# Last node chunk through Wm and its counts in the closing stage of a two-layer graph kernel

## The edit

One chunk instead of two is kept for the closing stage (`last_c = self.C - 1`). That chunk's `x2` is multiplied by Wm first, the product is split in three bf16 parts, and the closing stage adds counts times these parts to `acc` times Wm in the same PSUM bank; its counts are loaded into SBUF in the middle of the kernel. `acc` times Wm of the first six slabs is computed before the closing stage, each in a bank of its own. The last eight steps of the group loop take three node stages in each third of a step, the steps after it one. After the loop, blocks and `run_add`s are spread over the thirds of a step; the last group's `adds` and `segments` stand ahead of other work. The squares of a slab are one ScalarE instruction, VectorE sums them, ScalarE's root takes 1/D and eps, and GpSimd does the scaling. The check matmuls (`verdict`) come after the third slab.

```diff
-LAST = 2
+EARLY_P = 6
@@ Plan
     def ticks(self, g):
-        return 2 if g >= self.G - 16 else 1
+        if g >= self.G:
+            return 1
+        return 3 if g >= self.G - 8 else 2 if g >= self.G - 16 else 1
...
-        last_c = self.C - LAST
+        last_c = self.C - 1
...
+    def thirds(self, g):
+        todo = self.blocks.get(g, [])
+        old = self.ended_in(g - 1)
+        add_at = {r: POS * i // len(old) for i, r in enumerate(old)}
+        out, at = [[] for _ in range(POS)], 0
+        for i, (r, u, k) in enumerate(todo):
+            at = max(at, POS * i // len(todo), add_at.get(self.before.get(r), 0))
+            out[at].append((r, u, k))
+        return out, [[r for r in old if add_at[r] == p] for p in range(POS)]
@@ ScalarE
+                if k == 16 and last:
+                    act.wait_ge(l_P, 1)
+                    nc.scalar.copy(parts[0:r, 0, t0, :], psT[0:r, 0:D]).then_inc(S["p0"], 1)
...
-                for t in range(n):
-                    ins = nc.scalar.activation(junk[0:r, (s % 2) * 4 + t, :], ys[s][0:r, t, :], ACT.Square,
-                                               accum_out=st2[0:r, s % 2, 0, t:t + 1])
-                ins.then_inc(T["sq"], 1)
+                nc.scalar.activation(squared[s % 2][0:r, 0:n, :], ys[s][0:r, 0:n, :], ACT.Square).then_inc(T["sq"], 1)
@@ VectorE
-            for g in range(STEPS):
+            for g in range(G):
+                if g == G - 1:
+                    adds(g)
                 for r in adds_in.get(g, []):
                     run_add(r)
...
+            for g in range(G, STEPS):
+                if g == G:
+                    sums(G - 1, bases_now[G - 1])
+                for p in range(POS):
+                    for c, k in plan.due.get((g, p), []):
+                        stage(0, c, k)
+                    for r in plan.thirds(g)[1][p]:
+                        run_add(r)
...
-                nc.vector.tensor_scalar(st2[0:r, s % 2, 1, 0:n_], st2[0:r, s % 2, 0, 0:n_], 1.0 / D, EPS, ALU.mult,
-                                        ALU.add).then_inc(T["v"], 1)
+                nc.vector.tensor_reduce(st2[0:r, s % 4, 0, 0:n_], squared[s % 2][0:r, 0:n_, :], axis=AX,
+                                        op=ALU.add).then_inc(T["v"], 1)
...
             def slabs(k):
-                for s in range(SL + 3):
-                    if s < SL and k == 0:
-                        run_add(plan.final[s])
-                    if 0 <= s - 1 < SL:
-                        rows_in(k, s - 1)
-                    if 0 <= s - 2 < SL:
-                        variance(k, s - 2)
-                    if 0 <= s - 3 < SL:
-                        scale(k, s - 3)
+                for s in range(SL + 2):
+                    if s < SL:
+                        rows_in(k, s)
+                    if 0 <= s - 1 < SL:
+                        variance(k, s - 1)
+                    if 0 <= s - 2 < SL:
+                        inverse(k, s - 2)
+                    if k == 0 and s == 3:
+                        verdict(marks[0])
@@ GpSimd
+            def scales(k):
+                for s in range(SL):
+                    n, r = slab_blocks(s)
+                    pool.wait_ge(T["rs"], k * SL + s + 1)
+                    nc.gpsimd.tensor_mul(ys[s][0:r, 0:n, :], ys[s][0:r, 0:n, :],
+                                         st2[0:r, s % 4, 3, 0:n].unsqueeze(2).broadcast_to([r, n, D])).then_inc(T["o"], 1)
@@ TensorE
                 if k == 16:
                     pe.wait_ge(S["x2c"], i + 1)
+                    if v == 0 and c == C - 1:
+                        pe.wait_ge(s_acc, G)
+                        nc.tensor.matmul(psT[0:r, 0:D], aT[:, 0, 0:r], Wm_sb[:, :], start=True, stop=True).then_inc(l_P, 1)
...
+            def from_last(s):
...
+                for t in range(n):
+                    for i in range(3):
+                        ins = nc.tensor.matmul(bank[0:r, t * D:(t + 1) * D],
+                                               last_counts[0:LAST_R, s * SLAB + t * P:s * SLAB + t * P + r],
+                                               parts[0:LAST_R, i, LAST_T, :], start=False,
+                                               stop=t == n - 1 and i == 2, skip_group_check=True)
+                ins.then_inc(T["w"], 1)
...
+            for s in range(SL):
+                from_last(s)
+                if s >= 1 and s - 1 + EARLY_P < SL:
+                    products(s - 1 + EARLY_P)
+                if s == 2:
+                    verdict()
```

More of the change, by code:

```diff
@@ L112, in nodes_at @@
         for c in range(self.C):
-            while slots[nxt] < (self.done[c] + 1, int(self.ticks(self.done[c] + 1) > 1)):
+            first = self.done[c] + 1
+            while slots[nxt] < (first, int(self.ticks(first) > 1)):
                 nxt += 1
@@ L161, in dense_at @@
         g, spare = 0, 0.0
-        last_c = self.C - LAST
-        self.bank = []
+        last_c = self.C - 1
+        self.bank, self.before = [], {}
         ended = [-1] * BANKS
@@ L180, in dense_at @@
                     self.bank.append(turn % n)
+                    same = [i for i, k in enumerate(self.bank[:-1]) if k == turn % n]
+                    self.before[len(self.runs)] = same[-1] if same else None
                     cur = self.start(slab, best, left)
@@ L188, in dense_at, with ended_in @@
             g += 1
-        self.final = {}
         self.tail = max(g, self.last_node + 1, self.G)
[L191 to L195, removed]
-        assert not left
+        left -= {(s, last_c) for s in range(self.SL)}
+        assert not left
+    def thirds(self, g):
[7 more added lines that the diff above has]
+        return out, [[r for r in old if add_at[r] == p] for p in range(POS)]
+    def ended_in(self, g):
+        last = {}
+        for step in self.blocks:
+            for r, u, k in self.blocks[step]:
+                last[r] = max(last.get(r, 0), step)
+        return sorted(r for r in last if last[r] == g)
     def start(self, slab, cs, left):
@@ L337, in program @@
         st = sb("st", [P, 8, 4])
-        st2 = sb("st2", [P, 2, 4, 4])
-        junk = win[:, 0, 0:8 * D // TW, :].rearrange("p b t -> p (b t)").rearrange("p (k d) -> p k d", d=D)
+        st2 = sb("st2", [P, 4, 4, 4])
+        last_counts = win[:, :, :, :].rearrange("p s b t -> p (s b t)")[:, 0:PAIRS * PD]
+        squared = [hT, aT]
+        eps_col = sb("eps_col", [P, 1])
         viol = sb("viol", [P, 4])
@@ L426, in program @@
         t_out = sem("t_out")
+        l_cnt = sem("l_cnt")
+        l_P = sem("l_P")
         f_chk = sem("f_chk")
@@ L503, in program @@
                 unit_step[u_] = g_
-        for s_ in range(SL):
-            for r_, u_, k_ in plan.blocks["final", s_]:
-                unit_step[u_] = STEPS + s_
         UNITS = len(plan.units)
@@ L521, in program @@
         run_banks = [psD, psC[0], psC[1]]
-        tail_banks = run_banks + [psT]
         seen = {}
         for r_ in range(len(plan.runs)):
-            k_ = (r_ - plan.final[0]) % 4 if r_ >= plan.final[0] else plan.bank[r_]
-            bank_of[r_] = tail_banks[k_]
+            k_ = plan.bank[r_]
+            bank_of[r_] = run_banks[k_]
             before_in_bank[r_] = seen.get(k_)
@@ L539, in program @@
             last_unit[r_] = u_
+        run_of_slab = {}
+        for r_, (s_, _c) in enumerate(plan.runs):
+            run_of_slab[s_] = r_
+        RUNS = len(plan.runs)
+        tail_banks = [psI, psM[0], psM[1], psC[0], psC[1], psD]
+        product_in = {}
+        last_in_bank = {bank_of[r_].name: r_ for r_ in range(RUNS)}
+        for s_ in range(EARLY_P):
+            at_ = max(G + 1, run_step[run_of_slab[s_]] + 2, max(product_in, default=0))
+            if tail_banks[s_].name in last_in_bank:
+                at_ = max(at_, run_step[last_in_bank[tail_banks[s_].name]] + 2)
+            product_in.setdefault(at_, []).append(s_)
+        LAST_T, LAST_N = plan.chunks[C - 1]
+        LAST_R = plan.rows(LAST_T)
+        assert LAST_N == 1 and SLAB * (SL - 1) == LAST_T * P
         adds_in = {}
@@ L618, in load_slab, with load_last_counts @@
                              slab_rows(y_dram, s)).then_inc(t_y[max(0, s - EARLY + 1)], 16)
+            def load_last_counts(q):
+                a, b = q * PAIRS // 4, (q + 1) * PAIRS // 4
+                if q == 0:
+                    sp.wait_ge(c_dup, -(-CG // 4))
+                    for k in range(2):
+                        sp.wait_ge(c_st[k], 16 * len(range(k, PAIRS, 2)))
+                sp.dma_start(last_counts[0:LAST_R, a * PD:b * PD].rearrange("p (g f) -> p g f", f=PD),
+                             counts[a:b, 0:LAST_R, LAST_T * PD:(LAST_T + 1) * PD].rearrange("g p f -> p g f")
+                             ).then_inc(l_cnt, 16)
+            counts_end = plan.cg_step[-1] + 6
             x_at = {}
@@ L644, in _ @@
                     store_y(c)
+                if g in range(counts_end, counts_end + 8, 2):
+                    load_last_counts((g - counts_end) // 2)
```

(146 more changed lines are left out.)

2 lines of the change are left out of this document (removed).

## The computation

```python
msg  = relu(x[src] + edge_attr @ We.T + be)
aggr = segment_sum(msg, dst)                       # layer 0
h    = (1 + eps) * x + aggr
h    = relu(bn(h @ W1.T + b1)) @ W2.T + b2
h    = relu(layer_norm(h) * ln_g + ln_b + x)
x2   = layer_norm(x + h)
y    = segment_sum((x2[src]) @ Wm, dst) + x2 @ Wself   # layer 1
out  = layer_norm(x2 + y)
```

## Where the time went without the edit

| | |
|---|---|
| time, median of 3 runs | 2126.01 us (2124.59 to 2130.15) |
| profiled execution: its own time, its span | 2124.34 us, 2122.6 us |
| busy: PE, DVE, ACT, POOL | 81%, 59%, 45%, 73% |
| chain that ended last: POOL, issue, PE, DVE | 52%, 19%, 15%, 12% |
| closing stage, `products` L1667 | PE 13.2 us, 98 matmuls; eight of a slab take 1.06 us |
| closing stage, `rows_in` L1356 | DVE 8.2 us for 12 slabs, 690 to 691 ns each |
| stretch 2084 to 2094 us | PE busy 10.00 us, clock 0.83 |
| stretch 2094 to 2113 us | PE 18.85, DVE 18.44, ACT 11.67, POOL 0.00 us; clock 1.00 |
| stretch 2113 to 2123 us | PE 0.47, DVE 4.16, ACT 2.66 us |

### Profiler output for the unedited kernel

The page is one execution under the profiler, slowest core; times in us unless marked ns, Lnnn a source line. Parts: engine busy times, 40 slices in busy tenths (PEclk is TensorE's granted clock), DMA queues, the critical chain, the costliest instruction groups (busy, mean ns, idle before and its releaser), DMA issues.

```text
span 2122.6 us, 39127 instructions
## 1 busy us (share of the span) xinstructions
PE 1721.6 (81%) x14357; PEld 1349.3 (64%) x14357; DVE 1261.1 (59%) x1969; ACT 959.2 (45%) x2107; POOL 1558.2 (73%) x1642
## 2 busy tenths in 40 slices
PE   5578777778877878889888888999888897878786
PEld 4466666666766666767666766666565666655554
DVE  6658776776776676786677777343233333333357
ACT  3256565555555555655555555333223222323323
POOL 7777777777777777777777777777777777777760
PEclk9689899999999999999999999999989999989988
DMA  7546566556655656666766757676657656756665
GB/s 229 173 133 210 177 185 188 165 187 192 205 171 175 185 174 209 203 197 209 213 196 196 237 185 220 203 212 198 200 149 205 194 171 178 181 156 169 181 162 139
DMA packets 382052, 398.81 MB, mean 188 GB/s; under 512 B 176830, under 2 KB 316090, under 8 KB 381218
## 3 DMA queue, kind: packets, MB, share of 16 engines
q1 hardware_dynamic: 313186, 208.47, 34.0%
q0 software_dynamic: 52544, 108.57, 19.4%
q10 hardware_dynamic: 16128, 79.21, 9.6%
HBM read 306.54 MB, written 89.55 MB: 187 GB/s over the span
## 4 chain that ended last, share of the span: by engine, by line
POOL 52%; issue 19%; PE 15%; DVE 12%; DMA 1%; DVEq 0%; ACT 0%; SPq 0%; ACTq 0%; POOLq 0%
POOL xg L718 51%; DVE lr L1200 4%; PE psD L1582 4%; PE psM L1459 3%; PE psC L1516 3%; DVE lr L1198 3%; PE psT L1449 2%; PE psC L1582 1%; DMA xg<-x_plus_be,src_all 1%; DVE acc L1214 1%; DVE hot L1025 1%; DVE parts_r L1059 1%; POOL lr L750 1%; DMA ea<-in_edge_attr 1%; PE psT L1480 1%
## 5 line engine op out<-in xcount | busy, mean ns | idle before, releaser
L718 POOL DMA_INDIRECT xg<-x_plus_be,src_all x1568 | 1493.5, 952 | 477.9 <-issue 476.7
L1459 PE MATMUL psM<-WeT,eaT 128*128 128x128 f32 x3232 | 488.1, 299 | 151.5 <-DVE xg L1180 147.3
L1459 PEld LDWEIGHTS psM<-WeT,eaT 128*128 128x128 f32 x3232 | 439.7, 210 | 188.2 <-issue 159.5
L1180 DVE TENSOR_TENSOR xg<-psM,xg 128x512 f32<-128x512 f32 x404 | 259.4, 683 | 362.8 <-DMA xg<-x_plus_be,src_all 362.1
L831 ACT CAST cb_r<-psC 128x392 f16<-128x392 f32 x784 | 356.9, 494 | 251.7 <-PE psC L1516 244.9
L1516 PE MATMUL psC<-lr 128*128 128x196 f16 x3136 | 367.9, 256 | 124.5 <-DVE lr L1200 122.3
L801 ACT COPY eaT<-psT 128x512 f32<-128x512 f32 x404 | 237.0, 587 | 335.5 <-PE psT L1449 329.9
L1516 PEld LDWEIGHTS psC<-lr 128*128 128x128 f16 x3136 | 277.2, 103 | 171.0 <-DVE lr L1200 160.0
L1200 DVE TENSOR_TENSOR lr<-psI,keyd 128x3136 f16<-128x3136 f16 x196 | 348.6, 1779 | 0.0
L812 ACT ACTIVATE xg<-xg 128x512 f32<-128x512 f32 x404 | 253.3, 636 | 155.9 <-DVE xg L1180 129.8
L1167 DVE TENSOR_TENSOR acc<-acc,psT 128x64 f32 x202 | 44.8, 222 | 428.8 <-PE psT L1480 423.9
(11 more groups left out here) (177 smaller groups left out, 838.5 us busy)
## 6 DMA issues: line engine op xcount, KB each, us to landing
ea<-in_edge_attr SPq DMA_DIRECT2D x202, 512.0 KB
counts<-cb_r ACTq DMA_DIRECT2D x98, 784.0 KB
pn<-counts SPq DMA_DIRECT2D x108, 512.0 KB
xg<-x_plus_be,src_all POOLq DMA_INDIRECT x1568
pn<-counts SPq DMA_DIRECT2D x72, 256.0 KB
pn<-in_x SPq DMA_DIRECT2D x2, 1536.0 KB, 13.6
x_plus_be<-pn SPq DMA_DIRECT2D x2, 1536.0 KB
pn<-counts SPq DMA_DIRECT2D x21, 128.0 KB
```

The costliest lines, as they stand in the source:

```text
L718: pool.indirect_dma_start(rows_[:, j, :], None, table, bass.IndirectOffsetOnAxis(ap=index[:, j:j + 1], axis=0)).then_inc(signal, 16)
L1180: nc.vector.tensor_add(m, psM[h][:, :].rearrange("p (j d) -> p j d", j=JH), m).then_inc(s_pre, 1)
L1459: ins = nc.tensor.matmul(psM[h][:, j * D:(j + 1) * D], eaT[h][:, j, :], WeT[:, :], start=True, stop=True)
```

## Expected

GpSimd's gathers were taken to bound the kernel until about 2060 us; behind them, -4 + 3 - 7.5 - 3.5 + 1.5 = -10.5 us, probably a little more, gave 2114 us, between 2107 and 2122 us.

## Measured

The edit cost 0.60% of the run time.

The changed kernel takes 2137.42 us (median of 5 runs, 2135.78 to 2141.28), the kernel before in the same call 2125.03 us (2123.12 to 2130.15). The ratio is 1.0060, with a 95% interval of 1.0044 to 1.0075: it is slower, by 12.4 us on the medians. The profiled execution took 2141.28 us, the slowest of the five, with a span of 2139.5 us; stretches of its trace are to be read with some 4 us of caution.

The account below looks back on a forecast made before the run.

Parts of the forecast that it names:

- The closing stage would be about 9.5 us shorter: Closing stage: 13 slabs in about 21 instead of 28.5 us, one slab's filling 3.5 us shorter, early products taking 1.5 back.
- the 0.9 to 1.4 us estimated: Closing stage: each GpSimd scaling was to take 0.9 to 1.4 us, below VectorE's time.
- The slab's price: Closing stage: about 1.55 us of VectorE per slab, with TensorE below 1.95 us on average.
- the old pace of 2.19 us a slab: Closing stage before the change: 2.19 us a slab, taken as VectorE's pace, three passes of 0.69 us and small ones.
- I add 3 us: Last addition to acc to last chunk's third part: 11.4 us before, 3 us more for added and shared work.
- The change leaves the gathers alone: Kernel until about 2060 us: GpSimd's gathers bound it and would not change; only the 63 us behind them would.
- 4 us less: Last gather to last addition to acc: 12 us before, 4 us less with the last group put first.
- The way to the other side: Closing stage: GpSimd's two-operand pass taking 3 us, 13 scalings 39 us, time near 2131 us; slower had chance 0.06.

## Review

### Why the prediction was wrong

The forecast was 2114 us, 10 to 12 us faster; measured were 2137.4 against 2125.0 us, 12.4 us slower. The main cause: the products of chunk 15 (the last node chunk but one) with the counts of the 13 slabs, for each slab a block of TensorE matmuls and its share of VectorE's additions, were not removed from the closing stage but moved beside the last chunk's node stages, where they made that part 11.7 us longer; with them left out the kernel took 2125.2 us. Point by point:

- **The closing stage would be about 9.5 us shorter: right in size, misread in kind.** From the last node stage to the end it went from 38.9 to 28.8 us, 10.2 us less. GpSimd's scaling took 1.04 us of 128 x 512 elements, inside the 0.9 to 1.4 us estimated, and stayed below VectorE's pace of 1.25 us at the end. The slab's price had two errors that ran against each other: VectorE needed 1.25 instead of 1.55 us, but while slabs still had a product with Wm TensorE set the pace at 1.6 us. So the nearness of the sum is in part luck. And the prediction called the old pace of 2.19 us a slab VectorE's alone. TensorE had been just as full: 1.30 us for two chunks' products and 0.89 us for the product with Wm, 2.19 in all. Half of the 1.30 us belonged to chunk 15, and the change did not remove it but moved it. The Trainium skill has this engine's elementwise work as the slower choice ("GPSIMD Engine Reference", section 4.1: about 2 times for two inputs); here it took 1.04 against VectorE's 0.69 us, 1.5 times, and was off the path.
- **"I add 3 us" for the 13 blocks, their additions, the product with Wm and the early products between the last addition to acc and the last chunk's third part: the step that failed.** From that addition to the last node stage it went from 11.6 to 23.3 us, 11.7 more. The prediction gave no working for its 3 us, though the trace of the kernel before had the prices: a block takes 0.65 us of TensorE at full clock, so 13 take about 8 us, and a slab's product with Wm 0.89 us. In the kernel after TensorE was busy for 18.2 of the 23.3 us, 13.4 of them with 18 blocks (13 of chunk 15 and 5 of chunk 14) and 4.3 with early products. They go in program order with the stages, so three stages stood 2.4, 4.3 and 2.4 us behind them on TensorE, 8.7 us more than in the kernel before; four stages on VectorE stood behind additions of blocks, 2.4 us more than before; the product with Wm and its copies made 0.7 us. With the products of chunk 15 left out the part fell to 13.3 us and the kernel to 2125.2 us, 11.4 of the 12.4 us; that run takes away the blocks, the additions and their loads of counts at once. With the same blocks held back behind the early stages the kernel stayed at 2136.2 us, so their order is not what costs. From the last addition to the end TensorE is busy for 34.5 us in the old kernel and 34.8 us in the new one.
- **"The change leaves the gathers alone": failed.** The last gather ended at 2066.8 us instead of 2059.9 (2063.0 to 2069.2 in four other executions with the same loads). The last chunk's counts come in four loads of 106 partitions in rows of 128 bytes, through the queue that also feeds the edge attributes; the attributes' load behind each took 15 to 17 us to issue instead of 0.6, and after four of them GpSimd stood 6.1 us for a free buffer (3.2 to 5.3 us in the four others). With the counts cut into 14 loads the last gather ended at 2056.7 us, and at 2059.5 in a second such kernel; the first of the two took 2129.7 us, 6.9 us less against the kernel before. The prediction put these loads at nothing and gave no reason. The Trainium skill ("DMA: Bandwidth & Descriptors", Specifications) has transfers below 512 bytes off the line rate; the trace does not contradict it, but the 14 loads had rows of the same size, so the rows alone are not the cause here.
- **"4 us less" up to the last addition to acc, because the last group comes first: failed, with the sign reversed.** It went from 12.2 to 20.7 us in the profiled execution and to 17 or 18 us in five other executions with the same schedule. Three node stages in a third of a step put a stage of chunk 15 that waited 6.2 us for VectorE ahead of a relu of the last but one group. With two stages per third it was 11.2 us, and the kernel took 2132.9 us, 3.6 us less against before, the least certain of these gains, as the two intervals overlap a little.

Added up: -10.2 us in the closing stage, +11.7 up to the last node stage, +8.5 up to the last addition, +6.9 up to the last gather make the 16.9 us between the two spans, of which some 4 us are the profiled execution's own. Without chunk 15's products and with 14 loads the kernel took 2119.0 us, 4.8 us under the kernel before, so the closing stage's gain is real and is what the other parts consume. That kernel leaves out work which the kernel before does, so its 2119.0 us are no time that a complete kernel has reached.

The way to the other side that the prediction named, a GpSimd pass of 3 us, was not the one taken.

Left open: how much of the closing stage's 10.2 us comes from the new division of squares, sums and scaling among the engines and how much from the departed blocks. No run separated them. Nor did a run part TensorE's time on the moved blocks from VectorE's additions of them, or take away all of TensorE's waits for its loads of counts; their shares above are read from one trace each.

### What to carry to other kernels

Before calling a stage one engine's, add up the others: two can be full at once, and work that leaves the stage is only gained if it goes where its engine is idle, so compare an engine's busy time from a common point to the end before and after. Blocks put beside a chain of short dependent steps become part of it: here they held three of its steps for 9.1 us on TensorE and four for 4.3 us on VectorE. A load that is not urgent can still hold up what is issued behind it on its queue; here 14 loads in place of four gave back 6.9 us.

### What the runs showed of the hardware

- A load of 106 partitions by 24 or 25 rows of 128 bytes (about 2,600 rows) made the next load on the same queue take 15 to 17 us to issue; with 742 rows it was 4 to 7 us, and in the kernel before, without one, 0.5 to 0.6 us. The load behind was 512 KB each time, so here its issue time was set by what had been issued before it. The 14 issues took 82 us in all against 62 us for the four, and GpSimd's wait went from 6.4 to 0.6 us all the same.
- A GpSimd multiplication of 128 x 512 elements by a broadcast column took 1.04 us on average of twelve slabs, with VectorE and ScalarE busy beside it, and TensorE too in the first of them.
